# Where the sums of |w3| stand among ScalarE's copies, and how much of w3 is quantized ahead of the third product

### What does this kernel compute?

```python
def _quantize(w):
    gamma = jnp.mean(jnp.abs(w))
    return jnp.clip(jnp.round(w / (gamma + EPS)), -1.0, 1.0)

def _bitlinear(x, w):
    return jnp.matmul(x, _quantize(w).T)
...
# attention: over the 16 heads of one token; layer norm before and after, W_qkv, W_out
x = x + _layernorm(_L0_attn_ref(_layernorm(x), W_qkv, W_out, b_out))
# feed-forward: d = 2048, h = 5632
x1 = _bitlinear(n, w1)              # n = _layernorm(x)
x2 = _bitlinear(n, w2)
hidden = jax.nn.sigmoid(x1) * x2
x = x + _layernorm(_bitlinear(hidden, w3))
```

### What does the change do?

The sums of |w3| are spread over units 1 to 39 in place of 1 to 31, and those of a unit's first three places stand together behind its third copy in place of behind its first, second and third. The threshold of w3 is made in unit 40, so quantization of w3 starts two slab pairs later, and 24 of the 44 pieces are done ahead of the third product in place of 28. In the first half of the third product the weights of p1 and p5 swap their places, and the order in which they are loaded.

```diff
-PC_FFN = 28
-P0 = 8
+PC_FFN = 24
+P0 = 10
...
-PLACE = ({"p1": 0, "p5": 5, "p2": 1, "p6": 3, "p3": 6, "p7": 2, "p4": 4},
+PLACE = ({"p1": 5, "p5": 0, "p2": 1, "p6": 3, "p3": 6, "p7": 2, "p4": 4},
          {"p1": 7, "p5": 0, "p2": 5, "p6": 1, "p3": 6, "p7": 2, "p4": 3})
...
             sy.wait_ge(S["w3_st"], 16 * MP)
             sy.wait_ge(S["p4"], 84)
-            f_load(0, "p5")
+            f_load(0, "p1")
...
             sy.wait_ge(S["p4"], 86)
-            f_load(0, "p1")
+            f_load(0, "p5")
...
-            for p, freed in (("p5", "p1"), ("p2", "p5"), ("p6", "p2"), ...
+            for p, freed in (("p5", "p5"), ("p2", "p1"), ("p6", "p2"), ...
...
                 p = 4 * u + pos - 4
-                for j in range(max(23 * p // 16, 0), min(GJ3, 23 * (p + 1) // 16)):
+                for j in range(max(23 * p // 20, 0), min(GJ3, 23 * (p + 1) // 20)):
...
-                if g < 32:
-                    gam3_jobs(g, 0)
                 e_copy(g, 1, "p5", bank_y(g))
-                if g < 32:
-                    gam3_jobs(g, 1)
                 e_copy(g, 2, "p6", bank_x(g))
...
                     sigmoid(g, 0, 0, "c11")
-                if g < 32:
-                    gam3_jobs(g, 2)
+                if g < 40:
+                    for pos in range(3):
+                        gam3_jobs(g, pos)
                 if prev1:
                     sigmoid(g - 1, 1, None, "p4")
-                if g < 32:
+                if g < 40:
                     gam3_jobs(g, 3)
...
-                    if g == 32:
+                    if g == 40:
                         ve.wait_ge(S["gam3"], GJ3)
...
-                    if g == 32:
+                    if g == 40:
                         ve.wait_ge(S["gam_mm"], 2)
                         thresholds(2, 1, ps[4][:, 0:1])
...
-                if g == 32:
+                if g == 40:
                     te.wait_ge(S["gsum"], 3)
```

More of the change, by code:

```diff
@@ L457, in sync_program @@
             f_load(1, "p1")
-            for p, freed in (("p5", "p1"), ("p2", "p5"), ("p6", "p2"), ("p3", "p3"), ("p7", "p7"), ("p4", "p6")):
+            for p, freed in (("p5", "p5"), ("p2", "p1"), ("p6", "p2"), ("p3", "p3"), ("p7", "p7"), ("p4", "p6")):
                 sy.wait_ge(S[freed], 96)
```

### What did one profiled run look like?

How to read it: one execution, slowest core, us unless ns; L and a number is a source line. 1 busy time by engine, 2 the same in 40 slices (tenths; PEclk the granted TensorE clock), 3 DMA queues, 4 the chain that set the end, 5 groups by cost and what they waited for, 6 DMA issues and landing times.

```text
span 2674.9 us, 40501 instructions; the slowest of 8 cores (2653.4 to 2674.9 us)
## 1 busy us (share of the span) xinstructions
PE 2572.4 (96%) x12772; PEld 1198.0 (45%) x12772; DVE 1638.3 (61%) x2404; ACT 942.0 (35%) x2010; POOL 479.2 (18%) x740
## 2 busy tenths in 40 slices
PE   4999999999999997999999999999999999999997
PEld 2444444455545543444344444444444444444443
DVE  5122112344468677656566888888888578835666
ACT  0245333466546665554544222222222100001111
POOL 2100000000145452111111111121111111101112
PEclk9999999999999999999999999999999999999999
DMA  9888899899992664777675556655556889976775
GB/s 215 195 266 244 218 236 242 216 230 217 214 191 65 212 207 164 228 226 224 202 231 165 177 160 185 177 168 178 153 171 189 252 248 236 229 249 238 260 261 197
DMA packets 207775, 557.47 MB, mean 208 GB/s; under 512 B 39888, under 2 KB 95696, under 8 KB 182864
## 3 DMA queue, kind: packets, MB, share of 16 engines
q1 hardware_dynamic: 80208, 271.19, 29.7%
q10 hardware_dynamic: 59328, 181.69, 21.7%
q0 software_dynamic: 68032, 102.00, 21.2%
HBM read 524.12 MB, written 81.00 MB: 226 GB/s over the span
## 4 chain that ended last, share of the span: by engine, by line
PE 81%; DMA 10%; issue 3%; POOL 2%; DVE 2%; ACT 1%; ACTq 0%; SPq 0%; DVEq 0%; POOLq 0%
PE bank L1436 33%; PE bank L1442 19%; PE bank L1341 17%; PE bank L1319 8%; DMA g<-w 5%; PE bank L1396 4%; DMA WV<-wv 1%; DMA w3f<-w3set 1%; DMA xstg<-x 1%; DMA y_scr<-vout 1%; POOL sm L572 1%; POOL sm L511 1%; DMA Vb<-v_scr 1%; PE bank L1375 0%; ACT g L763 0%
## 5 line engine op out<-in xcount | busy, mean ns | idle before, releaser
L1436 PE MATMUL bank<-xf,wset 128*128 128x512 f16 x4928 | 1073.6, 380 | 29.7 <-ACT et L770 20.4
L1436 PEld LDWEIGHTS bank<-xf,wset 128*128 128x128 bf16 x4928 | 482.1, 98 | 619.3 <-issue 47.1
L1442 PE MATMUL bank<-fo,hf 128*128 128x512 fp8e4 x2464 | 534.0, 380 | 7.6 <-DMA fo<-w3f 6.3
L770 ACT ACTIVATE et<-bank 128x512 f32<-128x512 f32 x312 | 184.9, 593 | 794.6 <-PE bank L1442 405.4
L1341 PE MATMUL bank<-xT,wring 128*128 128x512 f16 x2048 | 447.9, 379 | 0.0
L1442 PEld LDWEIGHTS bank<-fo,hf 128*128 128x128 f16 x2464 | 241.4, 98 | 299.9 <-issue 10.6
L586 POOL DMA_DIRECT2D hs<-ht x176 | 147.9, 840 | 873.4 <-DVE ht L1148 582.1
L1341 PEld LDWEIGHTS bank<-xT,wring 128*128 128x128 bf16 x2048 | 198.9, 98 | 233.4
L669 ACT ACTIVATE gslot<-gslot 128x1024 f32<-128x1024 f32 x176 | 185.5, 1054 | 234.3 <-DMA gslot<-w 224.4
L1319 PE MATMUL bank<-WV,xT 128*128 128x512 bf16 x1024 | 229.1, 385 | 20.9 <-DMA WV<-wv 12.2
L1145 DVE TENSOR_TENSOR ht<-bank,et 128x512 f16<-128x512 f32 x132 | 90.9, 689 | 129.1 <-PE bank L1436 93.4
(11 more groups left out here) (117 smaller groups left out, 2324.5 us busy)
## 6 DMA issues: line engine op xcount, KB each, us to landing
raw<-w SPq DMA_DIRECT2D x112, 1024.0 KB, 6.0
gslot<-w ACTq DMA_DIRECT2D x176, 512.0 KB, 7.2
g<-w ACTq DMA_DIRECT2D x176, 256.0 KB, 4.5
hf<-hs ACTq DMA_DIRECT2D x60, 704.0 KB, 11.5
wring<-wqk POOLq DMA_DIRECT2D x64, 512.0 KB, 9.0
hs<-ht POOLq DMA_DIRECT2D x176, 128.0 KB, 4.3
fo<-w3f SPq DMA_DIRECT2D x14, 1408.0 KB, 10.3
xstg<-x SPq DMA_DIRECT2D x16, 1024.0 KB, 10.7
```

Of the source, the lines that this page charges most:

```text
L770: nc.scalar.activation(eslot(g, x)[:], bank[:], AF.Copy).then_inc(S[("e1", "e5", "e2")[x]], 1)
L1436: mm = nc.tensor.matmul(bank[:], W[:, o:o + 128], X[:, 512 * k:512 * (k + 1)], start=(first and k == 0), stop=(k == 7), skip_group_check=True)
L1442: mm = nc.tensor.matmul(bank[:], H[:, 128 * k:128 * (k + 1)], F[:, 512 * k:512 * (k + 1)], start=(first and k == 0), stop=(k == MP - 1), s ...
```

### How fast was the old version?

| what | value |
|---|---|
| time, median of 3 runs | 2684.64 us (2668.74 to 2901.05) |
| profiled execution, its time | 2676.48 us |
| its span, slowest core | 2674.9 us (cores 2653.4 to 2674.9) |
| TensorE busy / VectorE / ScalarE | 96% / 61% / 35% of the span |
| first to last matmul of units 0 to 87 begins | 1014.0 to 2136.6 us |
| sums of \|w3\| begin | 1047.6 to 1436.3 us |
| TensorE busy in 1500 to 1550 us | 50.00 us, 234 matmuls |
| TensorE busy in 1300 to 1350 us | 46.17 us, 206 matmuls, granted clock 0.97 |
| first matmul of unit 88 | 2116.06 us |
| quantized pieces after unit 88 | 16, from 2156.1 to 2333.9 us |
| VectorE's addition behind p2 of unit 95 | starts at 2368.48 us |
| loads of the second half's seven forms issued | 2339.45 to 2388.04 us |
| last of TensorE's waits in the third product | 6.33 us until 2148.03 us, for a load of w3's forms |

### What did the forecast say?

TensorE was taken to bound the units. Copy waits -13 us, clock -2 us and late pieces +3 us summed to -12 us from the profiled 2676.5 us: 2664 us, range 2647 to 2683 us.

### Did it help?

Run time went up by 2.0%.

The kernel became slower: 2727.68 us in the median of four runs (2717.91 to 2975.05) against 2678.06 us of four (2668.74 to 2901.05) for the kernel before. The ratio is 1.0197, 95% interval [1.0171, 1.0223]. The profiled execution took 2722.9 us, 46.4 us more than that of before (2676.48 us).

What follows compares the result with a forecast made beforehand.

Steps and rivals of the forecast that it cites:

- The step that failed: Units with sums of |w3|: the block behind the third copy ends near 15 to 16 us, next copy needed at 17.1 us.
- The gain: TensorE's 15.9 us in 12 waits for ScalarE's copies, 1050 to 1450 us: most go, -13 us, and -2 us for the clock.
- The late pieces: Four more pieces end in unit 95, p1's load starts near 2383 us, TensorE waits 2 to 6 us at unit 96: +3 us.
- the other six loads: Loads behind p1's at unit 96: come about as fast as they are used; no separate cost given.
- The swap of p1's and p5's places: Third product's first half: p5's load moves later and p1's earlier; neither held TensorE.
- The wait for p7's weights: 6.33 us wait for p7, whose place waits for the last piece stored before unit 89: stays.
- The way to a slower time: Block overruns the next unit's first copy by 0.7 us in 39 units, +27 us, 6 us at unit 96: 2694 us; slower by over 2% 0.03.

### Why was the prediction wrong?

A time 12 us shorter was forecast, 2664 us, at most 2683 us; the kernel after takes 2727.68 us in the median.

**The main cause is the block of sums of |w3| behind the third copy.** With everything else of the change in place and only the sums put back between the three copies, the third product starts at 2093.8 us in place of 2138.5 us: the block costs 44.8 us (medians of the cores), and TensorE's waits for ScalarE's copies are 1.9 us in place of 38.9 us. The rest of the 44.8 us goes along with the clock: over 1050 to 1560 us the granted clock was 0.96 to 0.98 with the block and 1.00 without. Placed alone into the kernel before, where a unit has more sums, it made the third product start 65.4 us later and the time 1.0289 times as long, [1.0266, 1.0313].

**The step that failed: a unit's sums were to end 15 to 16 us after the unit began, 1 us before the next unit's first copy must be done.** It was built on the median landing of 4.5 us for one load and 1.2 us more for each sum that follows. In one such block of the kernel after, on core 2, the third copy was done about 7.5 us after the unit began, as forecast (an estimate: it waits for the unit's first 32 matmuls, 6.9 us at 0.214 us each). But the third sum waited 2.02 us for its load, and the fourth another 3.41 us for one issued 7.3 us before its use, so that it began 4.1 us behind the third in place of 1.2 us. The last of the five sums was done near 1204.9 us, about 18 us after the unit began by the same estimate, a sigmoid that the forecast had not counted followed, and the next unit's first copy could start only at 1205.36 us; TensorE had stopped for 2.19 us. In every second unit such a block shares its time with a load of a 1024 KB slab of w1 or w2. With the slab loads cut to a quarter TensorE's waits per core fell to 7.1 us; with the sums' own loads left out they were gone. A median over all loads hid two kinds of blocks: 0.8 us of waiting in one, 5.4 us in the next.

The Trainium skill states, on the page DMA: Bandwidth & Descriptors under "Issuing engines are not separate DMA queues", that transfers started by different engines run on the same 16 DMA engines and interleave. The traces agree: SyncE's slab loads and ScalarE's loads for the sums are on two queues, and shortening the first brought TensorE's waits for the copies from 38.9 us to 7.1 us.

**The gain was credited to the wrong half.** Letting the copies go first was to remove most of the 15.9 us that TensorE waited for copies on the slowest core. What removes such waits is the longer spread over units 1 to 39: with the sums between the copies but 4.6 in a unit in place of 5.75, the waits fall from 12.3 us to 1.9 us in the cores' median, and the third product starts 16.4 us earlier than before. A likely reason, which no run isolates, is that between the copies a late load holds up one copy, which has time to spare, while in a block the late loads add up ahead of the next one. The Trainium skill, on the page DMA: Bandwidth & Descriptors under "Rules for kernel authors", advises to issue a transfer early, compute, and wait late. The traces agree: with the sums between the copies ScalarE waited 65.9 to 81.2 us per core for the loads, with the block 141.1 to 155.6 us.

**The late pieces: right path, wrong size.** Four more pieces of w3 beside the third product were put at +3 us, as a wait of 2 to 6 us for one load. That wait is there: on core 1 the loads of the second half's seven forms start about 5.5 us before the unit that needs them, about as forecast, and TensorE waits 3.00 us (on core 2, where the pieces' stores landed in 8.3 us in the median and not in 6.0 us, 12.16 us). But the other six loads were said to come about as fast as they are used, and nothing was put down for what they hold up. On core 1 they are issued within 6.63 us instead of over 40 us, the hidden rows and the rows of x and y land behind them, and a bank is freed late: 5.93 us more. All eight cores wait twice like this in units 96 and 97, 0.71 to 12.16 us and 1.41 to 7.38 us; without the four pieces no core stops there. The whole loss is 13.7 us (555.0 against 541.3 us), and without the four pieces it is gone: 540.4 us.

**What held.** The swap of p1's and p5's places costs nothing that shows, as 540.4 us was reached with it in. The wait for p7's weights near the start of the third product stays, as was said: 6.4 us after and 4.5 us before in the median of the cores.

**The sum by what was measured** on the cores' medians: -16.4 us for the spread, +44.8 us for the block, +13.7 us for the late pieces, +42.1 us; the slowest core's profiled times differ by 46.4 us. The way to a slower time was named, the block overrunning the next copy, and priced at 0.7 us in each of 39 units, 27 us; it was 19 waits of up to 5.8 us, 44.4 us on the slowest core, with the late pieces' loss beside it. Its 2694 us lay above the forecast's 2683 us at most, though only 1 us of spare time stood between it and the likely case.

### What carries over to other kernels?

When work that waits for its own loads is moved behind an engine's urgent instructions, add up the whole block with the landing that its loads have in that place, beside the other transfers issued then, not with the median of all; here 1 us to spare by medians was an overrun in every second unit. A wait that ends a series of loads also bunches them: price what shares the DMA engines with the bunch, not only the first load. And of two edits made at once, ask which one takes the wait away: fewer sums in a unit did, grouping them undid it.

### What did the runs show of the hardware?

In the kernel after, on core 2, loads of 256 KB for the sums landed in 3.1 us in the median of one unit (1206 to 1219 us) and 6.5 us in the next (1219 to 1233 us), where a load of 1024 KB started at 1222.0 us. Seven loads of 1408 KB issued within 6.63 us took up to 35.1 us to land (core 1). TensorE's waits cost more than they last: in the stretch with the 3.00 us wait on core 1 the granted clock was 0.87 in the mean, between its two levels of 1.2 and 2.4 GHz, after full clock (1.00) from 2395 to 2407 us, ahead of the wait:

```profile
2407.00:2420.00 13.00, 10.01 (x40) 4.04 (x39) 1.39 (x2) 0.60 (x1) 0.54 (x1) 0.87 0.99 329
```

The columns are the stretch and its length, busy time of TensorE, its weight loads, VectorE, ScalarE and GpSimd with instructions, the granted clock, the DMA engines' share and GB/s. The DMA engines were 99% busy. 40 matmuls ran there, where the kernel without the four pieces ran 62 in the same stretch of core 1.
